# An audio tower on one core: the opening's weight and layer-1 order, the setup transfers' place in the queue, and the slot index in one step

## The edit

Layer 1 of row 0 uses six PSUM banks instead of two, and its first groups wait for W1's low part only ahead of the matmul that reads it. W2 comes in four transfers, and VectorE splits it part by part; the first half of h1 is split in two pairs of blocks, and layer 2 of row 0 takes its first two outputs pair by pair. The setup of the attention weights on VectorE is cut in two: the scaling comes after row 1's first low part, and the splitting after the first warp weights. SyncE issues the eleven setup transfers ahead of row 0's tokens. The waits of TensorE, GpSimd and ScalarE for setup and constants are moved or left out, and two of the 14 pairs of warm-up matmuls go. The slot buffer has a place for every pair of position and expert, so that tokens above capacity need no other place, and two VectorE operations make the indices that nine GpSimd operations made.

```diff
-        slot_x = nc.dram_tensor("slot_x", [SLOTS + N, C], F32, kind="Internal").ap()
+        slot_x = nc.dram_tensor("slot_x", [N * E, C], F32, kind="Internal").ap()
...
+        def bank_l1(b, n):
+
+            return psC[n - 2] if row_is(b, 0) and 2 <= n < 6 else psA[n % 2]
...
-        WARM_UP = 14
+        WARM_UP = 12
...
-            sp.dma_start(W2f, W2.rearrange("(k p) n -> p k n", p=128)).then_inc(s_w2, 16)
+            for k in range(HK):
+                sp.dma_start(W2f[:, k, :], W2[k * 128:(k + 1) * 128]).then_inc(s_w2[k], 16)
...
-            sp.wait_ge(s_w2, 16)
-            load_tokens(0, None)
+            for k in range(HK):
+                sp.wait_ge(s_w2[k], 16)
             sp.wait_ge(s_zero, 2)
-            load_next_tokens(0, None)
...
+            load_tokens(0, None)
+            load_next_tokens(0, None)
             load_tokens(1, 0)
...
+            def h1_upper_first(pair):
+
+                after(act, c_g1, 0, 2 * pair + 2)
+                ks = slice(2 * pair, 2 * pair + 2)
+                copy(h1h[:, ks, 0, :], h1[:, ks, 0, :]).then_inc(s_h1h if pair == 0 else c_h1h.sem, 1)
...
                 gelu1(0, None, 0, 1)
+                h1_upper_first(0)
                 gelu1(0, None, 0, 2)
                 gelu1(0, None, 0, 3)
-                h1_upper(0, None, 0)
+                h1_upper_first(1)
...
-                if n >= 2:
+                if prev is None:
+                    if n >= 6:
+                        after(pe, c_g1, b, n - 5)
+                elif n >= 2:
                     after(pe, c_g1, b, n - 1)
...
+            def layer2_first(j, ks):
+
+                _, cols = half_cols(j)
+                for k in ks:
+                    pe.wait_ge(s_w2l, k + 1)
+                    if k < 2:
+                        pe.wait_ge(s_h1l, 1)
+                    else:
+                        after(pe, c_h1l, 0, 1)
+                    hi, lo = h1h[:, k, 0, cols], h1l[:, k, 0, cols]
+                    ps = psB[j][0:TP, :]
+                    mm(ps, lo, W2h[:, k, :], start=k == 0, stop=False)
+                    mm(ps, hi, W2l[:, k, :], start=False, stop=False)
+                    last = mm(ps, hi, W2h[:, k, :], start=False, stop=k == HK - 1)
+                if HK - 1 in ks:
+                    last.then_inc(c_l2.sem, 1)
...
-                layer2(0, None, 0)
+                layer2_first(0, (0, 1))
+                layer2_first(1, (0, 1))
+                layer2_first(0, (2, 3))
+                layer2_first(1, (2, 3))
                 layer1(1, 0, 0, 0)
-                layer2(0, None, 1)
                 layer1(1, 0, 0, 1)
                 layer1(1, 0, 0, 2)
                 layer2(0, None, 2)
-                setup()
...
+                if not ends(b):
+                    if prev is not None:
+                        after(dve, c_sct, prev, 48)
+                    vec.scalar_tensor_tensor(idx_s[:], pos[:], float(E), rm[:], ALU.mult, ALU.subtract).then_inc(c_idx.sem, 1)
+                    after(dve, c_idx, b, 1)
+                    vec.tensor_scalar(idx_g[:, bass.ds(b * GJ, GJ)], idx_s[:], float(SLOTS - 1), None, ALU.min).then_inc(c_idx.sem, 1)
...
             def opening():
-                h1_lower(0, None, 0)
                 x_lo_next(0)
                 bias2(0, None, 0)
                 bias2(0, None, 1)
                 h1_lower(0, None, 1)
-                setup()
                 bias2(0, None, 2)
-                bias2(0, None, 3)
                 dot3(0, None, 0)
                 dot3(0, None, 1)
+                bias2(0, None, 3)
+                h1_lower(1, 0, 0)
+                scale_weights()
+                bias2(0, None, 4)
                 dot3(0, None, 2)
                 dot3(0, None, 3)
-                h1_lower(1, 0, 0)
-                bias2(0, None, 4)
                 bias2(0, None, 5)
...
                 warp_weights(0, None)
+                split_weights()
                 h1_lower(1, 0, 1)
...
-            vec.tensor_copy(W2h[:], W2f).then_inc(s_prep, 1)
-            dve.wait_ge(s_prep, 4)
-            vec.tensor_tensor(W2l[:], W2f, W2h[:], ALU.subtract).then_inc(s_prep, 1)
+            for pair in range(2):
+                for k in (2 * pair, 2 * pair + 1):
+                    dve.wait_ge(s_w2[k], 16)
+                    vec.tensor_copy(W2h[:, k, :], W2f[:, k, :]).then_inc(s_w2h, 1)
+                    dve.wait_ge(s_w2h, k + 1)
+                    vec.tensor_tensor(W2l[:, k, :], W2f[:, k, :], W2h[:, k, :], ALU.subtract).then_inc(s_w2l, 1)
...
```

More of the change, by code:

```diff
@@ L106, in audio_tower @@
         rank = sb("rank", [TP, E])
-        tok = sb("tok", [TP, GJ])
         rank_e = sb("rank_e", [TP, 1])
@@ L202, in audio_tower @@
         keep = sb("keep", [TP, GJ])
-        place = sb("place", [TP, 5, GJ])
         idx_s = sb("idx_s", [TP, GJ], U32)
@@ L234, in audio_tower @@
         ohT = {PRIOR: neg_g[:], LAST: kT[0:TP, 0, 0:G]}
-        s_w1 = sem("s_w1"); s_b1 = sem("s_b1"); s_w2 = sem("s_w2"); s_w3 = sem("s_w3")
+        s_w2h = sem("s_w2h"); s_w2l = sem("s_w2l"); s_h1h = sem("s_h1h"); s_h1l = sem("s_h1l")
+        s_w1 = sem("s_w1"); s_b1 = sem("s_b1"); s_w2 = [sem(f"s_w2{k}") for k in range(HK)]; s_w3 = sem("s_w3")
         s_wr = sem("s_wr")
@@ L274, in audio_tower @@
         c_cnt = counted("c_cnt", 4); c_pos = counted("c_pos", 1); c_pp = counted("c_pp", 2)
-        c_keep = counted("c_keep", 1); c_idx = counted("c_idx", 9); c_sct = counted("c_sct", 48)
+        c_keep = counted("c_keep", 1); c_idx = counted("c_idx", 2); c_sct = counted("c_sct", 48)
         c_ck = counted("c_ck", 2); c_base = counted("c_base", 3)
@@ L507, in _ @@
                       allow_small_or_imprecise_dtypes=True).then_inc(s_const, 1)
-            pool.iota(tok[:], pattern=[[TP, GJ]], base=SLOTS, channel_multiplier=1,
-                      allow_small_or_imprecise_dtypes=True).then_inc(s_const, 1)
             pool.iota(rank_e[:], pattern=[[0, 1]], base=E, channel_multiplier=-1,
@@ L572, in scatter @@
                 pool.wait_ge(s_zfill, 32)
[L573 to L579, removed]
-                after(pool, c_idx, b, 1)
[L581 to L594, removed]
+                after(pool, c_idx, b, 1)
                 for j in range(GJ):
@@ L597, in scatter @@
                                             in_=xf[:, j, :], in_offset=None,
-                                            bounds_check=SLOTS + N - 1, oob_is_err=True).then_inc(c_sct.sem, 16)
+                                            bounds_check=N * E - 1, oob_is_err=True).then_inc(c_sct.sem, 16)
             def step(m, f, k, r):
@@ L614, in fetch @@
             def fetch(b, first, end):
-                after(pool, c_idx, SLOT_ROWS - 1, 9)
+                after(pool, c_idx, SLOT_ROWS - 1, 2)
                 pool.wait_ge(s_yst, 128)
@@ L624, in opening @@
                 differences(0, None)
-                pool.wait_ge(s_const, N_CONST)
                 sigmoid_pow(0, None)
@@ L669, in gelu1 @@
                     after(act, c_h1l, prev, i + 1)
-                nc.scalar.activation(h1[:, k, i, :], psA[n % 2][:, 0:HP], ACT.Gelu, bias=b1c[:, k:k + 1]).then_inc(c_g1.sem, 1)
+                nc.scalar.activation(h1[:, k, i, :], bank_l1(b, n)[:, 0:HP], ACT.Gelu, bias=b1c[:, k:k + 1]).then_inc(c_g1.sem, 1)
             def h1_upper(b, prev, i):
@@ L744, in own_sigmoid @@
             def own_sigmoid(b, prev):
+                after(act, c_z, b, TJ)
                 act.wait_ge(s_prep, N_PREP)
                 after(act, c_s, prev, 2)
-                after(act, c_z, b, TJ)
                 nc.scalar.activation(sg[:, 1], z[:], ACT.Exp, bias=b3n[:, 0:1], scale=-1.0).then_inc(c_sig.sem, 1)
@@ L1055, in layer1 @@
                 n = i * HK + k
-                if prev is None and i == 0 and k % 2 == 0:
-                    pe.wait_ge(s_prep, 2 + k // 2)
                 after(pe, c_xtl, b, i + 1)
-                if n >= 2:
+                if prev is None:
+                    if n >= 6:
+                        after(pe, c_g1, b, n - 5)
+                elif n >= 2:
                     after(pe, c_g1, b, n - 1)
@@ L1066, in layer1 @@
                 w = slice(k * 128, (k + 1) * 128)
-                split(psA[n % 2][:, 0:HP], W1h[:, w], W1l[:, w], xTh[:, i, :], xTl[:, i, :]).then_inc(c_l1.sem, 1)
+                ps = bank_l1(b, n)[:, 0:HP]
+                if prev is None and i == 0 and k % 2 == 0:
+                    pe.wait_ge(s_prep, 1)
+                    mm(ps, W1h[:, w], xTl[:, i, :], start=True, stop=False)
+                    mm(ps, W1h[:, w], xTh[:, i, :], start=False, stop=False)
+                    pe.wait_ge(s_prep, 2 + k // 2)
+                    mm(ps, W1l[:, w], xTh[:, i, :], start=False, stop=True).then_inc(c_l1.sem, 1)
+                else:
+                    split(ps, W1h[:, w], W1l[:, w], xTh[:, i, :], xTl[:, i, :]).then_inc(c_l1.sem, 1)
+            def layer2_first(j, ks):
[4 more added lines that the diff above has]
+                        pe.wait_ge(s_h1l, 1)
```

(37 more changed lines are left out.)

## The computation

```python
# 1: a length per token from a three-layer net, and a warp of 750 tokens to 375
h = gelu(x @ W1 + b1)                 # 128 -> 512
h = gelu(h @ W2 + b2)                 # 512 -> 512
lens = sigmoid((h @ W3 + b3)[..., 0]) # 512 -> 1
lens = lens / lens.sum(1, keepdims=True) * 375
h = warp(x, lens)                     # interpolation weights (375 x 750) @ x
# 2: linear attention on the layer-normalised rows
qkv = rmsnorm(layernorm(h)) @ w_qkv   # q softmax over channels, k over tokens (8 memory keys more)
h = h + rmsnorm(((k @ v.T).T @ q) @ w_out + b_out)
# 3: one of 16 experts per token
routes = argmax(softmax(xf @ switch_w.T + switch_b))
pos = rank of the token within its expert, over all rows
out = where(pos < capacity, expert_w[route] @ xf + expert_b, xf) * max(probs)
```

## Where the time went without the edit

| what | before |
|---|---|
| median of three runs | 397.14 us |
| profiled execution | 397.55 us, span 395.8 us |
| TensorE busy | 374.6 us (95%) |
| VectorE busy | 331.1 us (84%) |
| ScalarE busy | 227.5 us (57%) |
| GpSimd busy | 142.0 us (36%) |
| granted TensorE clock | 0.997 |

### Its profile

One profiled execution on the slowest core, in us unless ns is written; L12 is line 12 of the kernel. 1 busy time (PEld: TensorE's weight loads), 2 busy tenths in 40 slices (PEclk: granted clock), 3 DMA queues, 4 the chain that ended last, 5 costly groups with the idle time before them and its releaser, 6 DMA issues. The chain is left out here.

```text
span 395.8 us, 7949 instructions
## 1 busy us (share of the span) xinstructions
PE 374.6 (95%) x2706; PEld 326.0 (82%) x2706; DVE 331.1 (84%) x897; ACT 227.5 (57%) x432; POOL 142.0 (36%) x191
## 2 busy tenths in 40 slices
PE   7889989999999999999999999999999989999992
PEld 7667868898888889888888888888888778998892
DVE  3587759969897998889898989798998974988896
ACT  4633448915992499339943895279637743683200
POOL 6101110122168215831484038413840611106880
PEclk9999999999999999999999999999999999999998
DMA  7796002100200030002000200100000052241135
GB/s 220 192 228 235 2 1 55 30 2 3 84 2 20 3 84 2 21 1 84 2 18 5 84 2 11 58 1 1 17 7 0 9 144 69 70 131 31 40 83 127
DMA packets 16358, 21.58 MB, mean 55 GB/s; under 512 B 4882, under 2 KB 11880, under 8 KB 15886
## 3 DMA queue, kind: packets, MB, share of 16 engines
q1 hardware_dynamic: 12350, 18.30, 16.6%
q0 software_dynamic: 2880, 2.35, 2.5%
q10 hardware_dynamic: 1088, 0.42, 0.4%
HBM read 14.40 MB, written 6.62 MB: 53 GB/s over the span
## 5 line engine op out<-in xcount | busy, mean ns | idle before, releaser
L1081 PE MATMUL psB<-W2h,h1l 128*125 128x512 f32 x192 | 77.9, 406 | 2.0 <-DVE h2b L1623 1.3
L1082 PE MATMUL psB<-W2l,h1h 128*125 128x512 f32 x192 | 75.6, 394 | 0.0
L1083 PE MATMUL psB<-W2h,h1h 128*125 128x512 f32 x192 | 75.6, 394 | 0.0
L681 ACT ACTIVATE h2b<-h2b 125x512 f32<-125x512 f32 x48 | 30.1, 628 | 32.9 <-DVE h2b L1623 32.5
L1081 PEld LDWEIGHTS psB<-W2h,h1l 128*125 128x125 f32 x192 | 35.6, 185 | 9.9 <-issue 1.8
L1083 PEld LDWEIGHTS psB<-W2h,h1h 128*125 128x125 f32 x192 | 35.6, 185 | 8.9
L1082 PEld LDWEIGHTS psB<-W2l,h1h 128*125 128x125 f32 x192 | 35.7, 186 | 7.2
L670 ACT ACTIVATE h<-psA,b1c 128x376 f32<-128x376 f32 x64 | 35.4, 579 | 8.4 <-PE psA L1052 8.1
L1623 DVE TENSOR_TENSOR h2b<-psB,b2r 125x512 f32<-125x512 f32 x48 | 32.8, 686 | 8.0 <-PE psB L1083 7.8
L596 POOL DMA_INDIRECT slot_x<-xf,idx_s x18 | 32.5, 1807 | 7.8 <-issue 7.8
L1630 DVE CUSTOM_DVE_ANT_0 h2b<-h2b,W3r 125x512 f32<-125x512 f32 x48 | 32.9, 691 | 1.7 <-ACT h2b L681 1.4
(11 more groups left out here) (266 smaller groups left out, 967.8 us busy)
## 6 DMA issues: line engine op xcount, KB each, us to landing
xTf<-in_x_t SPq DMA_DIRECT2D x16, 187.5 KB, 2.6
xt<-in_x SPq DMA_DIRECT2D x8, 336.0 KB
slot_x<-eb_parts SPq DMA_DIRECT2D x2, 960.0 KB, 13.5
basef<-in_L_tok_W SPq DMA_DIRECT2D x1, 1024.0 KB, 6.9
ewT<-in_expert_t SPq DMA_DIRECT2D x1, 1024.0 KB, 9.3
ewf<-slot_x SPq DMA_DIRECT2D x2, 480.0 KB, 6.1
h2b<-slot_x SPq DMA_DIRECT2D x2, 480.0 KB, 8.5
slot_y<-h SPq DMA_DIRECT2D x4, 240.0 KB, 2.5
```

The costliest lines, as they stand in the source:

```text
L681: nc.scalar.activation(slot, slot, ACT.Gelu).then_inc(c_g2.sem, 1)
L1081: mm(ps, lo, W2h[:, k, :], start=k == 0, stop=False)
L1082: mm(ps, hi, W2l[:, k, :], start=False, stop=False)
L1083: last = mm(ps, hi, W2h[:, k, :], start=False, stop=k == HK - 1)
```

## Expected

TensorE was taken to bound the kernel (busy 19.82 of the 20 us from 60 to 80), so opening savings reach the end nearly whole: 3.3 + 1.5 - 0.3 = 4.5 us, giving 392.6 us, between 391.0 and 394.8.

## On the chip

The kernel now needs 0.86% less time.

The changed kernel takes 394.0 us (median of four runs, 393.8 to 394.69) beside 397.58 us for the kernel before on the same chip (four runs). The ratio is 0.9914, with a 95% interval from 0.9891 to 0.9936: faster by 0.9%, about 3.6 us. The profiled execution took 393.81 us with a span of 392.1 us; before it was 397.55 and 395.8.

What follows compares the result with a forecast made beforehand.

Steps and rivals of the forecast that it cites:

- layer 2 would start 3.3 us earlier: Opening, row 0: with six banks and W2 and h1l by pairs, layer 2 starts at 10.6 instead of 13.89, 3.3 us.
- the bias behind the splitting of Wq would give 1.5 us: Layer 2's 1.34 us wait for a bias behind that splitting on VectorE goes by moving it to idle time: 1.5 us.
- a new wait might cost 0.3 us: Opening on TensorE: a new wait for a Gelu of row 1 may cost 0.3 us.
- row 0's tokens could land later at no cost: Opening transfers: row 0's tokens land some 6 us later, still well ahead of the warp; no cost in the sum.
- GpSimd's shorter index work is off the path: Slot index on GpSimd: making it shorter neither gains nor costs time; no term in the sum.
- its way to a slower kernel: Two added VectorE operations in six rows cost 2.4 us, later tokens hold the first warp: about 399.5 us; slower 0.03.

## Review

### Why the prediction was right, and where its sum was off

The forecast was 392.6 us, faster, by 4.5 us, all of it from waits of TensorE in the opening. The kernel took 394.0 us, 3.6 us less than before.

**The main cause.** TensorE's opening waits went, and since TensorE is busy in 19.8 of every 20 us afterwards, most of that reached the end. It is shown by the kernel that has the changed opening and the old index: 392.9 us, about 4.5 us less than before. Inside it two things go together. With VectorE's setup of the attention weights back in its old place the kernel took 397.31 us, though layer 2 began as early as in the changed kernel (10.17 us): in the profiled execution, one of the longer ones, the first warp stood at 43.72 us, before it was 43.81. Five of its twelve executions took 394.6 to 395.9 us and kept most of the gain. With the setup moved but layers 1 and 2 as before, the kernel took 396.6 us, a gain of 0.7. With both the first warp stands at 39.16. The reason is what stands in program order between the earlier start and the rest of row 0's layer 2. On VectorE it was the setup, ahead of a bias that layer 2 needs: in that profiled execution the transfers had landed at 20.80 us, but VectorE worked on them until 26.20, TensorE stood idle for 2.92 us, and its granted clock fell to 0.50 behind that. On TensorE it was the wait for the same transfers: put back with the old order of transfers, in which they land at about 24 us, it cost 3.24 us in the profiled execution and 2.6 us in the median (396.58).

**That layer 2 would start 3.3 us earlier.** It was 3.73. The step held: with six banks layer 1 does not stop at all after 5.98 us, 0.49 us earlier than its start before, and the first half of h1l ends at 9.92, just in time. With only two banks layer 2 began at 12.93 and the kernel took 395.84 us. Of these 2.77 us about 0.7 were lost before any wait for a bank, so the banks carry about 2.1 us of the 3.73 when the rest is there. What the pairs alone carry was not tried.

**That the bias behind the splitting of Wq would give 1.5 us.** In the kernel with only that moved, the first warp came 1.57 us earlier. The step held in the opening. Its place was not quite free, though: in every kernel that has the splitting behind the first warp weights, the turning of row 0's xn waits 1.66 us, where it is 1.20 to 1.22 us with the setup in its old place. In the changed kernel GpSimd's next differences begin at 43.53, 0.03 us after a dot product of VectorE began, and take 2.08 us instead of 1.64; the norm that xn needs is behind them. That gave back 0.45 us, which the forecast did not have.

**That a new wait might cost 0.3 us.** A wait of 0.36 us stood there, but for row 1's turned tokens, which land no sooner, not for a Gelu. Up to the first warp the sum was right: 4.65 us, where 4.5 was forecast.

**That row 0's tokens could land later at no cost.** GpSimd began on them at 23.76 instead of 18.27 us, long before the warp. The step held for the changed kernel. But it brought the differences beside VectorE's work: with the setup in its old place, a subtraction of VectorE that ran beside two of them took 3.15 us instead of 1.76, and the second difference 1.96 us instead of 0.47.

**That GpSimd's shorter index work is off the path.** This step failed. The index alone made the kernel before slower, 399.28 us, ratio 1.0042 (of these 1.7 us about 0.6 belong to a setup transfer that landed later), and the changed kernel with the old index took 392.9. GpSimd is not on the path, but what it does next is a scatter, and a shorter index lets the scatter begin earlier. GpSimd's timeline in the changed kernel with the old index, for one row:

```profile
108.96 0.27 POOL L586 TENSOR_SCALAR place<-pos 125x3 f32<-125x3 f32 x1
...
113.92 0.43 POOL L599 TENSOR_SCALAR tok<-tok 125x3 f32<-125x3 f32 x1
...
115.40 2.23 POOL L603 DMA_INDIRECT slot_x<-xf,idx_s  x1 [0.79 <-issue]
```

and in the changed kernel, for the same row (in this stretch the changed kernel is 0.7 us ahead of the other):

```profile
108.39 1.44 POOL L578 DMA_INDIRECT slot_x<-xf,idx_s  x1 [0.24 <-issue]
110.13 1.80 POOL L578 DMA_INDIRECT slot_x<-xf,idx_s  x1 [0.30 <-issue]
112.24 1.33 POOL L578 DMA_INDIRECT slot_x<-xf,idx_s  x1 [0.30 <-issue]
```

The third scatter now ends while VectorE begins the warp weights (112.24 to 113.57, the weights from 113.12). The six first steps of that row took 2.21 us, with the old index 2.02. The shortest, the median and the longest of the six in ns, with the new index:

```profile
L1685 DVE TENSOR_SCALAR A<-neg_g,cs x6: 395/402/599, 113.1 to 114.9; 125x375 f32<-125x375 f32 x6
```

and with the old:

```profile
L1710 DVE TENSOR_SCALAR A<-neg_g,cs x6: 404/406/410, 113.8 to 115.5; 125x375 f32<-125x375 f32 x6
```

So one step is longer, the first, which runs beside the end of the scatter. It is so in four rows, and in a fifth two steps take 0.80 and 0.67 us. With the old index a scatter begins beside the last of the six (115.40), and no step is longer. So not every overlap with a scatter costs; what in the scatter does was not shown. Over all rows the mean is 435 ns instead of 409. The warp waits for these weights. The waits of TensorE's weight loads from 56 to 300 us (us in total, times, longest), in the changed kernel:

```profile
PEld psC L1118 <- DVE A L1688: 1.6, 6, 0.4
```

and with the old index:

```profile
PEld psC L1143 <- DVE A L1713: 0.9, 5, 0.2
```

This 0.7 us is most of the 1.1 us that the changed kernel loses between row 0 and row 6. The two operations added to VectorE, 0.16 and 0.17 us a row, are not where it is lost: they stand ahead of a bias, and TensorE runs through that stretch (101 to 108 us) without a gap. The changed kernel is 0.74 us ahead at the turning of xn before it (85.13 and 85.87) and still 0.72 us ahead where the weights begin (113.12 and 113.84). The forecast had named just these two operations as its way to a slower kernel: a cost was there, but not through them. The remaining 0.4 us are spread over single places and their cause was not shown.

Between row 6's and row 7's turning of xn the changed kernel needs 40.9 us where the kernel before needs 41.4. The four runs built from the changed kernel need 40.7 to 40.9 us there, the two built from the kernel before (the setup moved alone, the index alone) 41.4 and 42.0. What of the change brings it was not isolated.

### What to carry to other kernels

Find the events that an earlier start does not bring forward (here the landing of the setup transfers, and VectorE's work on them) and every engine's wait for them; an earlier start only pays whole if none of these stays in its way in program order. Work taken from an engine with time to spare also moves what that engine does next: look at what the earlier operation will run beside, above all for GpSimd and VectorE. Read a gain at several places along the span (here 4.65, 4.20 and 3.7 us), since the place where it shrinks names the cost.

### What the runs showed of the hardware that was not expected

Operations of VectorE and GpSimd that overlap can stand behind each other whole. With the setup in its old place, a GpSimd difference (23.03 us, 1.56 us long, in the kernel before 1.58) was followed 0.02 us later by a VectorE subtraction, which took 3.15 us instead of 1.76; the next difference came in the subtraction's time and took 1.96 us instead of 0.47. The Trainium skill, SBUF — State Buffer, section Who interferes with whom, states that a VectorE instruction with two SBUF inputs contends with a GpSimd instruction that reads SBUF, and that the one that issues first holds the shared port for its whole length while the other is blocked. The trace agrees: the first difference is not longer, the subtraction is so by 1.39 us, and the second difference ends 0.3 us after the subtraction (26.51 and 26.20).

GpSimd's scatters can also cost VectorE time: the step of the warp weights that ran beside the end of a scatter took 0.60 us instead of 0.40, and one that ran beside the start of a scatter was not longer. That is small for each row, and the largest part of what the shorter index gave back.

A wait of TensorE can cost a second time through its clock. With the setup in its old place TensorE stood idle from 24.2 to 27.1 us. The granted clock was 1.00 from 27 to 28 us, 0.73 from 28 to 29, 0.50 (1.2 GHz) from 29 to 31 and 1.00 again from 32, and this cost about 1.5 us beside the 2.92 us of the wait. It does not follow every such wait: behind the 3.24 us that TensorE waited where its own wait was put back, the granted clock stayed at 1.00 (20 to 40 us).
